# Two attention layers and two feed-forward layers on one core: later copies of the high halves, four score banks in one tile, another PSUM bank for one projection group

**Trace summary.** One profiled execution on the slowest core, in us unless ns is written; L12 is line 12 of the kernel. 1 busy time (PEld: TensorE's weight loads), 2 busy tenths in 40 slices (PEclk: granted clock), 3 DMA queues, 4 the chain that ended last, 5 costly groups with the idle time before them and its releaser, 6 DMA issues.

```text
span 924.0 us, 17960 instructions
## 1 busy us (share of the span) xinstructions
PE 754.3 (82%) x6360; PEld 438.9 (48%) x6360; DVE 648.2 (70%) x1537; ACT 515.4 (56%) x1095; POOL 379.2 (41%) x612
## 2 busy tenths in 40 slices
PE   1855889888898888787988997777787978798996
PEld 1643655454554544333655763343344434345664
DVE  8974675858667685843676577788888888867443
ACT  2556446646564655454444564566677766554553
POOL 7313123464553543214363473223334432354653
PEclk9979688998989988777998998799999998769998
DMA  9005333142140403000000047054145423000111
GB/s 260 2 1 102 45 105 75 31 91 55 22 75 2 75 8 69 1 2 1 1 1 1 15 89 164 1 104 74 37 68 89 68 52 44 1 1 17 30 30 45
DMA packets 64857, 45.12 MB, mean 49 GB/s; under 512 B 9600, under 2 KB 63456, under 8 KB 64768
## 3 DMA queue, kind: packets, MB, share of 16 engines
q1 hardware_dynamic: 64768, 43.97, 23.8%
HBM read 30.34 MB, written 13.43 MB: 47 GB/s over the span
## 4 chain that ended last, share of the span: by engine, by line
PE 41%; DVE 24%; issue 13%; ACT 9%; POOL 5%; SPq 1%; DMA 1%; POOLq 0%; DVEq 0%; ACTq 0%
PE bank L902 6%; PE bank L887 5%; DVE pr L1082 5%; POOL r L1709 4%; PE bank L1407 4%; PE bank L847 4%; DVE rden L1093 4%; PE bank L813 4%; PE bank L867 4%; PE bank L923 3%; DVE nd L1090 3%; DVE rown L1099 2%; PE bank L249 2%; PE bank L1422 2%; PE bank L832 2%
## 5 line engine op out<-in xcount | busy, mean ns | idle before, releaser
L887 PE MATMUL bank<-qs,ks 114*128 114x328 f16 (+1 forms) x512 | 158.2, 336 | 32.6 <-ACT pr L978 19.3
L1056 DVE TENSOR_REDUCE mx<-bank 82x3 f32<-82x492 f32 (+1 forms) x192 | 113.5, 606 | 52.2 <-PE bank L847 51.1
L902 PE MATMUL bank<-pr,vp 82*32 82x164 f32 x2048 | 138.9, 348 | 12.7 <-ACT pr L981 12.4
L978 ACT ACTIVATE pr<-bank 82x328 f32<-82x328 f32 x256 | 107.0, 436 | 54.9 <-PE bank L887 53.1
L1082 DVE TENSOR_SCALAR pr<-bank 82x328 f32<-82x328 f32 x256 | 113.5, 483 | 20.7 <-PE bank L887 19.9
L1137 POOL TENSOR_TENSOR ol<-on,oh 128x164 f16<-128x164 f32 x64 | 31.8, 497 | 194.8 <-ACT oh L1015 194.8
L981 ACT ACTIVATE pr<-pr 82x1312 f32<-82x1312 f32 x64 | 82.9, 1296 | 35.3 <-DVE pr L1082 34.9
L847 PE MATMUL bank<-ks,qs 112*128 112x164 f16 x512 | 76.7, 262 | 21.7 <-DVE mx L1056 20.1
L887 PEld LDWEIGHTS bank<-qs,ks 114*128 114x128 f16 (+1 forms) x512 | 49.1, 102 | 90.8 <-ACT pr L978 32.3
L902 PEld LDWEIGHTS bank<-pr,vp 82*32 82x32 f32 x2048 | 43.2, 115 | 85.6 <-issue 52.2
L1015 ACT ACTIVATE oh<-on 128x164 f16<-128x164 f32 x64 | 21.7, 339 | 106.6 <-DVE on L1103 106.6
(11 more groups left out here) (227 smaller groups left out, 1624.8 us busy)
## 6 DMA issues: line engine op xcount, KB each, us to landing
qs<-bounce SPq DMA_DIRECT2D x112, 82.0 KB, 3.2
ks<-bounce SPq DMA_DIRECT2D x112, 82.0 KB, 4.1
bounce<-qkh SPq DMA_DIRECT2D x32, 164.0 KB, 2.3
bounce<-qkl SPq DMA_DIRECT2D x32, 164.0 KB, 2.8
out<-r SPq DMA_DIRECT2D x8, 320.0 KB
r<-in_txt SPq DMA_DIRECT2D x4, 512.0 KB, 9.9
r<-in_L_ffn_w SPq DMA_DIRECT2D x2, 1024.0 KB, 7.9
xs<-in_x SPq DMA_DIRECT2D x3, 576.0 KB, 6.8
```

The source lines that it names most:

```text
L887: pe.matmul(self.expb[g % self.ER][:, 0:T].rearrange("p (h q) -> p h q", h=2), ks_flat[par][0:self.KX, k0:k0 + P], qs_pair[par][0:self.KX, ...
L902: m = pe.matmul(self.avb[c][32 * jj:32 * jj + 32, hh * S:(hh + 1) * S], vp[par][:, bb, kt, c * JJ + jj, hh, :], pr[:, t % PR, jj, hh * S:( ...
L978: act.activation(pr[:, t % PR, jj, :], self.expb[g % self.ER][0:SH, 0:T], ACT.Exp, scale=DH ** -0.5).then_inc(s["ex"], 1)
L1056: v.tensor_reduce(mx[:, bb, qt, 8 * hh + p0:8 * hh + p0 + n], self.maxb[u % 2][0:SH, 0:n * S].rearrange("p (h k) -> p h k", h=n), AX.X, AL ...
```

**Timings so far.**

- time, median of 3 runs: 925.12 us (923.92 to 929.41)
- profiled execution: 925.71 us, span 924.0 us
- busy: TensorE, VectorE, ScalarE, GpSimd: 754.3, 648.2, 515.4, 379.2 us
- shares of the chain that ended last: PE 41%, DVE 24%, issue 13%, ACT 9%, POOL 5%
- DVE rden L1093 (the reciprocal in normalise): 64 instructions, mean 1178 ns
- ACT oh L1015 (the copy of a high half): 64 instructions, mean 339 ns
- POOL ol L1137 (the low half): 64 instructions, mean 497 ns
- PE bank L887 (scores): 512 instructions, mean 336 ns
- ACT pr L978 (exponential, first attention): 256 instructions, mean 436 ns

**Task.**

```python
h = concat([tok(x), txt], axis=1)                       # (16, 164, 256)
h = h + attn0(layernorm(h))
h = h + ffn0(layernorm(h))
h = h + attn1(layernorm(h))
h = h + ffn1(layernorm(h))

def attn0(x):
    q, k, v = heads(x @ w_qkv)
    q, k = layernorm(q) * q_gamma + q_beta, layernorm(k) * k_gamma + k_beta
    return softmax(q @ k.T / sqrt(Dh)) @ v @ w_proj

def attn1(x):
    xn = layernorm(x) * ln_gamma + ln_beta
    q, k, v = heads(xn @ Wq.T), heads(xn @ Wk.T), heads(xn @ Wv.T)
    scores = clip(q @ k.T * Dh ** -0.5 * 0.5, -10.0, 10.0)
    return x + 0.1 * (softmax(scores) @ v @ Wo.T + bo)
```

**Modification.** It has three parts. The ScalarE copies of the high halves (`high_out`) and the GpSimd subtractions behind them (`low_out`) move to later steps: quarters 0 and 1 from steps 15 and 23 to 15 + LAG and 23 + LAG, quarter 2 from step 31 to step LAG - 1 of the next tile, quarter 3 from 5 + LAG to 7 + LAG of the next tile. LAG is 2 in the first attention and 3 in the second. In the last tile of the first attention the scores rotate over four banks (2 to 5) instead of two (4 and 5), and the feed-forward layer behind it waits for all but two of the exponentials instead of the last maxima. In the second attention, for tiles 2 to 7, group k = 2 of the queries and keys is written to bank 1 instead of bank 0.

```diff
             def qk_bank(self, a, k):
-                return 1 if not self.first and a < 2 else k % 2
+                return k % 2 if self.first else int(a < 2 or k > 0)
...
+            def ring(self, i):
+                return 4 if self.first and i == LAST else self.ER
+
+            def score_bank(self, i, g):
+                return bank[2 + g % 4] if self.first and i == LAST else self.expb[g % self.ER]
...
-                if NS * i + g >= self.ER:
-                    pe.wait_ge(s["ex" if self.first else "cl"], NS * i + g - self.ER + 1)
+                if self.first and i == LAST and g < 2:
+                    pe.wait_ge(s["mx"], UPS * NT)
+                elif NS * i + g >= self.ring(i):
+                    pe.wait_ge(s["ex" if self.first else "cl"], NS * i + g - self.ring(i) + 1)
...
# act_step
-                if i and g == 5 + self.LAG:
+                if i and g == self.LAG - 1:
+                    self.high_out(act, l, 2)
+                if i and g == 7 + self.LAG:
                     self.high_out(act, l, 3)
                 if has_b and g in (w["VAL"] + 1, w["VAL"] + 3):
                     self.copy_values(act, b, (g - w["VAL"] - 1) // 2)
-                if g in (15, 23, 31):
-                    self.high_out(act, i, (g - 15) // 8)
+                if g in (15 + self.LAG, 23 + self.LAG):
+                    self.high_out(act, i, (g - 15 - self.LAG) // 8)
...
# pool_tile: low_out(i, 2) leaves the end of tile i, low_out(l, 2) comes ahead of low_out(l, 3)
                 if i:
+                    self.low_out(p, l, 2)
                     self.low_out(p, l, 3)
...
-                self.low_out(p, i, 2)
# pool_tile2
+                self.low_out(p, l, 2)
                 if has_a:
                     self.low_qk(p, a, range(0, 1))
                 self.low_out(p, l, 3)
...
-                self.low_out(p, i, 2)
# Gated.up
-                    pe.wait_ge(self.att.s["mx"], UPS * NT)
+                    pe.wait_ge(self.att.s["ex"], NS * NT - 2)
# the feed-forward loops behind each attention (0 and 1 alike)
                         if (i, m) == (0, 0):
+                            att0.high_out(act, LAST, 2)
                             att0.far_halves(act, LAST, 3)
...
                         if (i, m) == (0, 1):
                             att0.ln.pool_lo(p, LAST - 1)
+                            att0.low_out(p, LAST, 2)
```

More of the change, by code:

```diff
@@ L762, in fused_block @@
         assert 10 * T + 4 * D <= 3 * KD * F0 and 11 * T <= 3 * KD * F0
+        LAST = NT - 1
         class Attention:
@@ L883, in scores @@
                     pe.wait_ge(*bank_free)
-                if NS * i + g >= self.ER:
-                    pe.wait_ge(s["ex" if self.first else "cl"], NS * i + g - self.ER + 1)
+                if self.first and i == LAST and g < 2:
+                    pe.wait_ge(s["mx"], UPS * NT)
+                elif NS * i + g >= self.ring(i):
+                    pe.wait_ge(s["ex" if self.first else "cl"], NS * i + g - self.ring(i) + 1)
                 k0 = (c * JJ + jj) * T + bb * S + kt * SH
-                pe.matmul(self.expb[g % self.ER][:, 0:T].rearrange("p (h q) -> p h q", h=2), ks_flat[par][0:self.KX, k0:k0 + P],
+                pe.matmul(self.score_bank(i, g)[:, 0:T].rearrange("p (h q) -> p h q", h=2), ks_flat[par][0:self.KX, k0:k0 + P],
                           qs_pair[par][0:self.KX, :, c * JJ + jj, bb * S:(bb + 1) * S], start=True, stop=True).then_inc(s["sc"], 1)
@@ L977, in exponentials @@
                         act.wait_ge(s["av"], 8 * i + t - PR + 1)
-                    act.activation(pr[:, t % PR, jj, :], self.expb[g % self.ER][0:SH, 0:T], ACT.Exp, scale=DH ** -0.5).then_inc(s["ex"], 1)
+                    act.activation(pr[:, t % PR, jj, :], self.score_bank(i, g)[0:SH, 0:T], ACT.Exp, scale=DH ** -0.5).then_inc(s["ex"], 1)
                 elif jj == 3:
@@ L1727, in fused_block @@
         att1.MEAN, att1.SPREAD = 15, 27
-        LAST = NT - 1
         with nc.allow_non_contiguous_dma(reason="rows of a head"), nc.Block() as block:
@@ L1926, in _ @@
                         if (i, m) == (0, 0):
+                            att1.high_out(act, LAST, 2)
                             att1.far_halves(act, LAST, 3)
@@ L2090, in _ @@
                         att1.low_qk(p, 2, range(4))
-                        att1.low_out(p, 0, 2)
                 for i in range(NT):
@@ L2097, in _ @@
                             att1.ln.pool_lo(p, LAST - 1)
+                            att1.low_out(p, LAST, 2)
                         if (i, m) == (0, 2):
```

**After the run.** Run time stayed within half a per cent, down by 0.46%.

| | before | after |
|---|---|---|
| time, median of 17 runs | 925.12 us (920.23 to 929.41) | 920.22 us (914.88 to 929.14) |
| ratio to before, 95% interval | | 0.9954 (0.9934 to 0.9974) |
| profiled execution | 925.71 us, span 924.0 us | 925.47 us, span 923.8 us |

The kernel is 0.46% faster, about 4.3 us; 912 us had been forecast. The page after: span, busy times, shares of the chain.

What follows compares the result with a forecast made beforehand. In the attentions TensorE was taken to set the pace, held up by the engines that free its banks. Terms 10 + 4 + 1 - 2 = 13 us off 925 gave 912 us, with 900 to 923 us at 8 in 10.

Steps and rivals of the forecast that it cites:

- about half back, 10 us: Both attentions: moving the high-half copies by LAG steps recovers about half of TensorE's 19.3 us of waits for exponentials, 10 us.
- ScalarE's standstill: In front of the high-half copies ScalarE stands still 106.6 us in all, waiting for VectorE's quotient; later copies remove that.
- Four banks in the last tile: Last first-attention tile, about 39 us without maxima to make: four banks let scores run ahead, perhaps 1 us more gain.
- The third projection group in bank 1: Second attention: removes the 7.9 us wait for the centred norm; counted as 4 us because VectorE's clips are close behind.
- The late quarter 3: Second attention: copy now behind that of queries and keys, delaying the output projection up to 0.5 us in seven tiles; 2 us lost.
- The waits that were said to stay with VectorE: VectorE is occupied during normalise and divide, its maxima come late; TensorE's 20.1 us of waiting for them stays or grows.
- The rival: Exponential waits become maxima and clip waits; quarter 3 delays 14 output projections 1 us; about 935 us; over 1% slower: 0.06.

**Why the prediction was wrong: the keys' loads were not in the sum.**

The forecast was 912 us (900 to 923); measured were 920.22 us, a ratio of 0.9954 (0.9934 to 0.9974). The measured time lies in the range, which was 23 us wide, but the gain was a third of the forecast 13 us.

**Main cause of the small gain.** In the first attention TensorE reaches the maxima of the next tile sooner, and finds the stacked keys, which come by DMA, not yet loaded. In tiles 3 to 5 of the eight (0 to 7) the late copies brought the score of step 8 from 9.06 to 7.77 us after a tile's first score, so TensorE is ready for the first maxima matmul at 9.3 us instead of 10.4, while the loads land at 9.8 to 10.7 us (9.4 to 9.8 before). In tile 2 it is ready at 9.3 us, and they land at 14.0 us (11.7 before). TensorE's waits for this DMA went from 1.5 to 10.0 us, 4.75 us of them in tile 2 (1.5 before; 4.9 and 3.4 us in two other kernels with the late copies, 1.8 and 1.7 us in two without), which grew from 42.6 to 46.3 us and took back more than tiles 3 to 5 gained together (122.7 to 120.5 us). With the loads of the stacked queries and keys left out for tiles 2 to 7, so that TensorE worked on what tiles 0 and 1 had left, the changed kernel took 907.41 us (0.9816), and the kernel before, without the same loads, 924.48 us (0.9997). So the loads cost the changed kernel 1.38%, 12.8 us, and the one before nothing measurable. That is more than the waits: in the first six tiles (242.1 us with the loads, 229.3 us without) TensorE waited 8.6 us for them, and its own work took 206.28 us at a granted clock of 0.95, against 200.59 us at 0.98. Whether the waits brought the clock down was not tried.

**Where the gain that is left comes from.** The last first-attention tile has no maxima and no loads for a next one. From the seventh of the eight tiles to the second attention the kernel took 208.5 us before and 202.5 us after; with nothing changed but the four score banks of the last tile, 202.4 us.

**The change itself made the loads later.** GpSimd makes the low half of attention quarter 1 ahead of the low halves of the queries. With its copy two steps later, the first store of these halves was issued 2.48 us instead of 4.03 us before the next tile. With that one subtraction put behind the queries and keys the loads landed 0.4 to 1.1 us sooner in tiles 3 to 5 and the waits for the DMA fell to 4.0 us; the kernel took 916.66 us, a ratio of 0.9919 (0.9890 to 0.9949), whose interval overlaps that of the change without it. A wait of 3.4 us in tile 2 stayed. Four weight loads stand ahead of the keys in the queue there, but they do so before the change too, where the wait was 1.5 us; how much of it they cause was not tried.

Step by step:

- From the late copies, "about half back, 10 us" of TensorE's 19.3 us of waits for exponentials: this is the step that failed. It looked for the next limit on VectorE alone and put the wait for the keys' loads at nothing; that wait is 10.0 us. ScalarE's standstill went as said (106.6 to 27.1 us), and TensorE's waits for the maxima stayed as said (20.1 to 20.4 us). The waits for exponentials did fall by 8.4 us (19.3 to 10.9), 6.2 us of that in the last tile. Without the loads a steady tile gains 1.07 us, so 7 tiles would give 7.5 us, by estimate: near the size. With them, the late copies alone measured 0.9976 (0.9949 to 1.0002): tile 2 grew to 46.4 us, tiles 3 to 5 gained 1 to 2 us together, and the last tile went from 33.0 to 26.6 us.
- Four banks in the last tile, taken as 1 us beyond the late copies: too small for the part alone. The forecast took the stretch from 395 to 434 us for this tile, 39 us at a clock of 0.73; the tile took 33.0 us, and 11 us of that stretch were feed-forward layer. Alone they measured 0.9943 (0.9923 to 0.9964), about 5 us, and the waits for exponentials there went from 7.0 to 1.8 us, with 3.1 us of new waiting for the last maxima ahead of the tile. Of the 19.3 us that the forecast halved, 7.0 us lay in this one tile; a list of waits over that tile would have shown it. The parts do not add up: alone they give 0.24, 0.57 and 0.26%, together 0.46%. The late copies and the four banks remove the same waits in the last tile (the last two tiles and the layer behind them take 199.3 us with the copies, 202.4 us with the banks and 202.5 us with both, against 208.5 us). Beside the late copies the four banks may even cost: the copies alone leave 2.9 us of these waits and none for the last maxima, both together 0.8 us and 3.1 us. The late copies and bank 1 without the four banks were not measured.
- The third projection group in bank 1, taken as 4 us: the wait of 7.9 us for the centred norm went away as said, but 7.6 us came back behind it, 3.9 us of them where the transposes of the next layer's weights wait for the same bank, the rest at exponentials and clips, where traces of unchanged code differ by 1 to 2 us as well. The forecast named the clips and not the bank's other users. Alone it measured 0.9974 (0.9948 to 1.0000), so between nothing and 5 us.
- The late quarter 3, charged with 2 us: TensorE waits once for a late low half in the second attention, 0.5 us, and 3.4 instead of 2.9 us behind the first. Too large.
- The waits that were said to stay with VectorE stayed. The rival, in which the waits for exponentials turn into waits for maxima and clips and quarter 3 holds the output projection by 1 us in 14 tiles, did not come: the waits for maxima are 20.4 us (20.1 before) and those for clips 13.4 us (11.9 before). Its figure of about 935 us is also not what its terms give, 925 + 14 = 939 us, unless the 4 us of bank 1 are still counted as gain.

The Trainium skill says in "Perfetto Trace Analysis", section "Optimization Strategy", that one is to find the gaps on the limiting engine, see which semaphore ends each, and ask how that dependency can start sooner. The trace agrees: the gap that mattered after the change is ended by the keys' DMA, and starting its chain 1.8 us sooner (4.26 instead of 2.48 us ahead of the tile) took 6.0 of 10.0 us off it and went with a time 0.35% lower, though the intervals overlap. The same page, section "Matmuls", advises to rotate independent matmul groups through different PSUM banks, so that the reading of one overlaps the next. The last tile agrees: with four banks for two, 7.0 us of waits became 1.8 us, at the price of 3.1 us for banks that the last maxima still held.

**What to carry to other kernels.**

Before counting a wait as gain, list what the waiting engine needs next and by how much it is early: here the keys landed 9.4 to 9.8 us into a steady tile for a use at 10.4 us, so 0.6 to 1.0 us per tile was all that could be won there, and in tile 2, where TensorE already waited 1.5 us for them, nothing. When an instruction moves to a later step, follow everything that stands behind its reader on the in-order engines; here a subtraction on GpSimd held up a DMA chain that does not use its result. And split a sum of waits by stretch, since a third of this one sat in a tile with other limits.

**What the runs showed of the hardware.**

A load of 82 KB took 4.1 us from issue to landing (the keys, median of 112). Twelve loads of this size took 5.7 us of issuing in a steady tile (2.69 and 3.00 us for six each), and the last lands at 280.4 us, 10.1 us after the first issue at 270.31 us, so more than half of the way was issuing. In tile 2, behind four weight loads of 256 KB, the same twelve took 5.5 us to issue before the change (2.78 and 2.75 us) and 7.2 us after it (4.33 and 2.86 us), 1.9 us of which went to a single one. The same code took 3 to 4 us more or less in one stretch of 240 us from trace to trace: 240.3 us at a granted clock of 0.92, and 237.0 and 236.8 us at 0.96.
